# A graph network's edge loops: two turns of eight groups in one iteration on VectorE and TensorE

**Profile.** The page is one execution under the profiler, slowest core; times in us unless marked ns, Lnnn a source line. Parts: engine busy times, 40 slices in busy tenths (PEclk is TensorE's granted clock), DMA queues, the critical chain, the costliest instruction groups (busy, mean ns, idle before and its releaser), DMA issues.

```text
span 2826.3 us, 69993 instructions
## 1 busy us (share of the span) xinstructions
PE 2142.6 (76%) x13109; PEld 1669.1 (59%) x13110; DVE 1843.0 (65%) x8359; ACT 1259.2 (45%) x3766; POOL 1669.2 (59%) x1823
## 2 busy tenths in 40 slices
PE   5667777777777777786777677777777778999996
PEld 3466566665666666645666566666656655565554
DVE  6677777777777777758777777777777775010102
ACT  3445555555555555534555555555555554010001
POOL 3567777777777777737777777777777770000000
PEclk9779999999998998999999999999999999999998
DMA  5723444444444444464444444444444447747571
GB/s 198 220 69 100 119 117 118 115 118 116 116 119 115 116 117 113 121 225 115 116 116 118 116 118 119 117 115 114 119 115 117 118 117 333 293 196 316 235 311 58
DMA packets 269614, 411.58 MB, mean 146 GB/s; under 512 B 51788, under 2 KB 225670, under 8 KB 266488
## 3 DMA queue, kind: packets, MB, share of 16 engines
q1 hardware_dynamic: 209554, 291.70, 28.8%
q0 software_dynamic: 55440, 116.19, 17.6%
q10 hardware_dynamic: 4566, 3.04, 0.4%
HBM read 252.58 MB, written 158.16 MB: 145 GB/s over the span
## 4 chain that ended last, share of the span: by engine, by line
PE 30%; issue 23%; DVE 23%; DVEq 12%; ACT 8%; DMA 1%; POOL 0%; ACTq 0%; SPq 0%; POOLq 0%
PE bank L1507 14%; DVEq L876 6%; DVE oh_key L981 4%; DVE hT L961 4%; PE bank L1425 4%; PE bank L1410 3%; DVE neg_max L973 3%; ACT hT L1237 3%; ACT shrink L1231 3%; DVE running L991 3%; PE bank L1380 3%; PE bank L1418 2%; DVE here L961 2%; DVE oh_low L979 2%; ACT hT L1229 2%
## 5 line engine op out<-in xcount | busy, mean ns | idle before, releaser
L561 POOL DMA_INDIRECT msg<-table,stage x1664 | 1579.2, 949 | 620.8 <-issue 480.1
L1229 ACT ACTIVATE hT<-hT,neg_max 128x256 f32<-128x256 f32 x832 | 422.3, 508 | 852.5 <-DVE neg_max L973 836.0
L1418 PE MATMUL bank<-ident,hT 128*128 128x128 f32 x1664 | 377.5, 311 | 394.1 <-ACT hT L1229 389.8
L1425 PE MATMUL bank<-msg,hT 128*128 128x130 f32 x3328 | 598.3, 305 | 1.6 <-ACT hT L1242 1.6
L1410 PE MATMUL bank<-ident,msg 128*128 128x128 f32 x3328 | 558.1, 294 | 1.4 <-DMA msg<-table,stage 1.2
L949 DVE SCALAR_TENSOR_TENSOR acc<-acc,shrink,bank 128x130 f32 x832 | 286.7, 345 | 346.5 <-PE bank L1425 276.3
L1418 PEld LDWEIGHTS bank<-ident,hT 128*128 128x128 f32 x1664 | 183.9, 149 | 555.0 <-ACT hT L1229 547.1
L991 DVE SCALAR_TENSOR_TENSOR running<-running,keep,bank 128x200 f32<-128x200 f32 x1188 | 495.7, 417 | 9.5 <-PE bank L1435 0.7
L1410 PEld LDWEIGHTS bank<-ident,msg 128*128 128x128 f32 x3328 | 477.0, 206 | 18.3 <-DMA msg<-table,stage 3.1
L1425 PEld LDWEIGHTS bank<-msg,hT 128*128 128x128 f32 x3328 | 475.5, 205 | 3.1 <-ACT hT L1242 2.5
L961 DVE CUSTOM_DVE_ANT_0 hT<-bank,hT 128x256 f32<-128x256 f32 x832 | 349.1, 420 | 111.0 <-ACT hT L1237 106.8
(11 more groups left out here) (257 smaller groups left out, 1643.2 us busy)
## 6 DMA issues: line engine op xcount, KB each, us to landing
counts<-running SPq DMA_DIRECT2D x1188, 100.0 KB
count_in<-counts SPq DMA_DIRECT2D x24, 4900.0 KB, 14.2
msg<-table,stage POOLq DMA_INDIRECT x1664
table<-rows_out SPq DMA_DIRECT2D x50, 520.0 KB, 2.8
erows<-edge_rows SPq DMA_DIRECT2D x208, 54.0 KB
edge_rows<-H SPq DMA_DIRECT2D x12, 512.0 KB, 4.9
Wsb<-in_L_gnn_W_dram ACTq DMA_DIRECT2D x2, 512.0 KB, 9.3
out_dram<-hN SPq DMA_DIRECT2D x2, 448.0 KB
```

What stands on the lines that cost most here:

```text
L561: pool.indirect_dma_start(msg[:, k, t, 0:width], None, source, bass.IndirectOffsetOnAxis(ap=stage[:, column:column + 1], axis=0),).then_in ...
L1229: act.activation(prob[:, k % 2, :], logit[:, k % 2, :], ACT.Exp, bias=neg_max[:, m:m + 1]).then_inc(s.pd, 1)
L1418: ins = pe.transpose(bank[2 + k % 2][:, t * P:(t + 1) * P], prob[:, k % 2, t * P:(t + 1) * P], ident[:, :])
L1425: ins = pe.matmul(bank[4 + k % 2][:, 0:ROW], probT[:, k % 2, t * P:(t + 1) * P], msg[:, k, t, :], start=(t == 0), stop=(t == 1))
```

**Timings so far.**

- time, median of 3 (lowest to highest): 2829.23 us (2827.68 to 2831.7)
- profiled execution: time, span: 2828.13 us, 2826.3 us
- granted TensorE clock, mean: 0.938
- busy: PE, PE weight load: 2142.6 us (76%), 1669.1 us (59%)
- busy: DVE, ScalarE, GpSimd: 1843.0 us (65%), 1259.2 us (45%), 1669.2 us (59%)
- chain that ended last: PE 30%, issue 23%, DVE 23%, DVE's queue 12%, ScalarE 8%
- of it, the line of DVE's block loads (L876): 6%

**Task.**

```python
xw = jnp.einsum('nf,rfg->rng', h, W)
out_j = xw[edge_type, src]
out_i = xw[edge_type, dst]
logits = jax.nn.leaky_relu((out_i @ q + out_j @ k)[:, 0], 0.2)
alpha = _segment_softmax(logits, dst, n)
agg = jax.ops.segment_sum(alpha[:, None] * out_j, dst, num_segments=n)
h = relu(agg + b)
...
# GCN, three times
msg = (h @ W)[src] * norm[:, None]
out = jax.ops.segment_sum(msg, dst, num_segments=n) + b
```

**Patch.** The hardware loops of DVE and PE run over pairs of turns. An iteration loads the block numbers of both turns with one instruction (eighteen on DVE, sixteen on PE), then does the sixteen groups, and branches once. So that the loops start at even turns, DVE writes out eight and four turns, and PE six and two. GpSimd, ScalarE and SyncE are as before.

```diff
-PEELED = (7, 4)
+PEELED = (8, 4)
+PE_PEELED = (6, 2)
...
# DVE
-                def turn(i):
+                def turn(i, b):
                     whole = isinstance(i, int)
                     first = whole and i == 0
-                    b = [None, None, *blocks(0, TURN)] if first else blocks(i * TURN - 2, TURN + 2)
...
                 for i in range(PEELED[l]):
-                    turn(i)
-                with dve.Fori(PEELED[l], TURNS) as i:
-                    turn(i)
+                    turn(i, blocks(i * TURN - 2, TURN + 2) if i else [None, None, *blocks(0, TURN)])
+                with dve.Fori(PEELED[l] // 2, TURNS // 2) as pair:
+                    b = blocks(pair * (2 * TURN) - 2, 2 * TURN + 2)
+                    turn(pair * 2, b[0:TURN + 2])
+                    turn(pair * 2 + 1, b[TURN:2 * TURN + 2])
...
# PE
-                def blocks(first):
+                def blocks(first, count):
                     return nc.values_load_multi_w_load_instructions(
-                        blk_row[0:1, bass.ds(first, TURN)], engines=(mybir.EngineType.PE,), min_val=0, max_val=NB,
+                        blk_row[0:1, bass.ds(first, count)], engines=(mybir.EngineType.PE,), min_val=0, max_val=NB,
...
-                def turn(i):
+                def turn(i, b):
                     whole = isinstance(i, int)
                     first = whole and i == 0
-                    b = blocks(i * TURN)
...
-                for i in range(COUNT_FROM[l] + 1):
-                    turn(i)
-                with pe.Fori(COUNT_FROM[l] + 1, TURNS) as i:
-                    turn(i)
+                for i in range(PE_PEELED[l]):
+                    turn(i, blocks(i * TURN, TURN))
+                with pe.Fori(PE_PEELED[l] // 2, TURNS // 2) as pair:
+                    b = blocks(pair * (2 * TURN), 2 * TURN)
+                    turn(pair * 2, b[0:TURN])
+                    turn(pair * 2 + 1, b[TURN:2 * TURN])
```

More of the change, by code:

```diff
@@ L96, in gnn_kernel @@
     assert TURNS % 2 == 0 and (TURNS + 1) * TURN <= SLOTS and COUNT_FROM[0] * TURN > NB and PEELED[1] * TURN > NB
+    assert all(n % 2 == 0 for n in PEELED + PE_PEELED) and all(n > c for n, c in zip(PE_PEELED, COUNT_FROM))
     X_FIRST = 8
```

**Outcome.** New time over old: 1.0182, so slower.

The changed kernel takes 2880.31 us (median of 4, 2879.65 to 2880.48) against 2828.45 us before: a ratio of 1.0182, 95% interval 1.0168 to 1.0197. It is slower by 52 us. The page after shows about as much work as before, and many more packets on q14, the second queue of instructions (before: 30 packets, 0.25 MB).

The account below looks back on a forecast made before the run. The edge loop was taken as bound almost jointly by GpSimd's gathers and DVE's chain. With 46 DVE gaps gone, 98 turns save 0.45 us each, 44 us off 2828.45, giving 2785 us, range 2763 to 2830.

Parts of the forecast that it names:

- the gap of a pair: DVE's idle time at branch and load: 46 of the 2.8 us gaps go, the remaining ones take 2.8 to 4.7 us.
- The load: DVE's load of eighteen block numbers for two turns: between 2.29 and 4.1 us, against 2.29 for ten.
- The gathers' rate: GpSimd's 16 gathers a turn, 0.944 us each plus issue, limit two turns to 39.8 to 40.4 us.
- its share of the gain: Turns fall to about 20.15 us; 98 looping or late turns of both layers save 0.45 us each, 44 us.
- DVE's own chain: DVE's steps between accumulations in the edge loop: 17.4 us a turn without the gap, 20.3 with it.
- The way to the slower side: DVE's load grows 0.83 us a number to 9 us: 44.3 us a pair, kernel 2970 us; slower had chance 0.15.
- PE's longer load: PE's load of sixteen numbers may rise to 2 or 3 us, but falls beside DVE's longer one.

**Why the prediction was wrong.**

The prediction was 2785 us, faster by 44 us; the kernel became slower by 52 us, 2880.31 against 2828.45.

The main cause is a standstill of 3.07 us on DVE at every branch back of layer two's loop, which did not exist before (0.22 us). The doubled body of 381 instructions, from place 47 of a piece on, ends at 428, past the three pieces of 128 (384) that account for all the loops here, so its head is fetched again, as the packets show: in each of the 23 standstills a packet of instructions starts 1.1 to 1.6 us after the branch, and the head runs 1.8 to 2.0 us after the packet. In all 116 packets of 8 KB move in the loop of layer two, 3 before the change, and none in layer one, where the body has 361 instructions and happens to fit. Layer two's pairs went from 41.1 to 44.2 us, 24 x 3.1 = 75 us lost; layer one's from 41.4 to 40.4, 22 x 1.0 = 22 us won.

That place and length decide this, and not the load, PE's part or the layer, is shown by a kernel with 23 loops of DVE. One-turn bodies filled up to 368 or 400 instructions got the same standstill of 2.8 to 3.0 us, bodies up to 272 did not have it, and of seven paired loops of equal length four had it and three not. Layer one's loop, left at its length and moved 63 instructions on, got it too, and its pairs rose from 40.4 to 43.5 us. With the pairing kept in layer one alone the kernel took 2812.8 us, a ratio of 0.9947 to the kernel before. One thing stays open: no run has layer two's pairs without the standstill, so whether the pairing gains there what it gains in layer one isn't shown. If the standstill costs 3.1 us a pair there as in layer one, they would come out at 41.1 us, where they were.

The step that failed is the gap of a pair. The gap is the idle time of DVE between two pairs, with the branch and the load of block numbers. The prediction put it at the old gap of 2.8 us plus up to 1.8 for the longer load, 2.8 to 4.7 us in all: the rest of the gap, 0.5 us with the branch, was taken to stay as it was when the body doubled. Layer one's gap is 4.66 us, inside that bound; layer two's is 7.5. Nothing in the prediction asked whether a body twice as long can be branched back over as cheaply. The trace before could have raised the question, not answered it: next to no instruction packets moved in the loops (3 in 990 us), so each iteration ran from instructions that were already there, and how many fit was shown by no row. The runs show it: three pieces of 128 instructions account for all 33 loops of DVE that differ in length or place over these kernels, and one packet of 8 KB starts per 125 to 133 instructions where DVE runs through them for the first time.

The load was sized rightly, between 2.29 and 4.1 us: it takes 4.05. The gathers' rate as the lower bound was right too: layer one's pairs take 40.4 us, 20.2 a turn, where 20.15 was forecast, and its share of the gain, 1.0 us a pair, is the forecast 0.9. GpSimd's waits for PE there fell from 39.6 to 18.1 us in 750. When DVE loaded 24 numbers from a multiple of eight on, in 1.60 us, those pairs fell to 40.03 us with 3.4 us of waits of GpSimd for PE in 750 us, and no further. So this half of the mechanism was right, and for layer one the size as well. DVE's own chain was sized a little short: the prediction took 17.4 us a turn without the gap from one turn, 34.8 a pair, while layer one's pair after the change is 35.7 us without its gap of 4.66.

The way to the slower side that was named, a load that grows by 0.83 us a number to 9 us for eighteen, did not happen. It gave 44.3 us a pair, and layer two's measured 44.2 is near it by chance, by another cause. The times of the loads differ with where they begin: DVE's eight numbers in 0.62 us begin at a multiple of eight, its ten in 2.29 us two short of one. From such a multiple on 24 cost 1.60 us, 0.07 each; from two short of one ten and eighteen cost 0.23 each. On DVE the start and the count changed together, and the fast counts are all multiples of eight. SyncE's loads of window places keep the count at six: in the changed kernel those that begin at a multiple of four took 0.89 us (median of 99), and those that begin two behind one 1.44 us (median of 99). So there the start alone makes the difference, and a multiple of four is enough.

That PE's longer load would do no harm was right, but its half of the change was undervalued. With PE's loops left at one turn and DVE's paired the kernel took 2929.66 us, 49 us more than the changed one. DVE's pair then meets PE's branch and load halfway, and one step of 2.3 us becomes 3.4. PE's own doubled body, 546 instructions, is branched back over in 0.27 us as before, so of these two engines only DVE stands still.

The range, 2763 to 2830 us, left out every case in which a doubled body costs something at the branch, and the chance of 0.15 for slower stood on the load alone.

**What to carry to other kernels.**

Before unrolling a hardware loop, count the instructions of its body on each engine, register operations and waits included, and look after the change for instruction packets inside the loop and for a time of some 3 us from the branch to the loop's head. On DVE here bodies up to 272 instructions were free of it in every place measured and those of 363 and more never were. By three pieces of 128 held, a body of up to 257 is free wherever it lies and one above 384 nowhere, an estimate from these loops. Between, a shift of the loop's start by instructions ahead of it can switch it on (361 instructions passed from place 22 and stood still from 40), so a body that only just fits can't be relied on. Count in the executed records of the trace: a count by the program's listing was 24 instructions off at layer two, and a loop placed by it still stood still. Where registers are loaded from a row of numbers, begin the load at a multiple of eight and drop what isn't needed: that alone gave back 71 us here, with the standstill still in layer two.

**What was not expected of the hardware.**

- A branch back over a body that touches four pieces of 128 instructions, by the places fitted above, cost DVE 2.8 to 3.9 us with one packet in the wait and 3.7 to 4.7 us with two, and near five packets of 8 KB an iteration; over one that touches three at most, 0.3 us. The branch instruction itself takes 62 to 68 ns for 56. Measured on DVE; PE branches back over 546 instructions in 0.27 us.
- A body of 361 instructions passed and one of 363 from the same start did not; the same 361 passed at places 0, 18 and 22 of a piece of 128 and stood still at 40, 62, 84, 85 and 106.
- DVE's load of 24 block numbers takes 1.60 us, of 18 begun two short of a multiple of eight 4.05 us, of 10 so begun 2.29 us, of 8 begun at a multiple 0.62 us. SyncE's loads of six take 0.89 us from a multiple of four and 1.44 us from two behind one.
- Left open: what layer two's pairs would take without the standstill, what the lower granted clock (0.89 for 0.95) adds to them, why two packets start in some waits and one in others, and why two turns of layer two took 41.4 us for 41.1 when only layer one was paired.
